# One decoder layer on eight cores: q and k projected without the rotation, ten early matmuls of zeros in place of three, clears moved to VectorE

## The chip, the cores and the metric

The kernel runs on the eight cores of one Trainium2 chip, two dies of four cores. Each core takes its eighth of the batches and a copy of all weights, and no core waits for another. The time is device microseconds of the slowest core. A core has five engines that work through their own lists in order: TensorE (PE; its weight loads are PEld), VectorE (DVE), ScalarE (ACT), GpSimd (POOL) and SyncE (SP), which only issues DMAs here. They meet at semaphores.

## What is computed

`x` and `ctx` are 64 sequences of 64 tokens with 128 features. With `ln(x) = (x - mean) / sqrt(var + 1e-5)`, the layer is:

```python
def rope(x):                        # x: (B, H, T, D); the angle depends on the HEAD, not on the token
    freqs = arange(H)[:, None] * inv_freq[None, :]
    sin, cos = sin(freqs)[:, None, :], cos(freqs)[:, None, :]
    x1, x2 = x[..., ::2], x[..., 1::2]
    return stack([x1 * cos - x2 * sin, x1 * sin + x2 * cos], -1).reshape(x.shape)

q, k, v = heads(ln(x) @ w_qkv + b_qkv)              # 16 heads of depth 8
scores = einsum('bhtd,bhsd->bhts', rope(q), rope(k)) / sqrt(8)
x = x + merge(softmax(scores) @ v) @ w_fc + b_fc
r[t] = 0.9 * r[t-1] + ctx[t] * ctx[t]               # over the tokens
x = x + ln(x) * r
h = ln(x)
e = argmax(relu(h @ W1 + b1) @ W2 + b2)             # one of 8 experts per token
x = x + h @ expert_W[e] + expert_b[e]
```

Within a head q and k are turned by the same angles, so their product is the product of the unturned ones.

## The kernel before

A core has 8 sequences, that is four tiles (t = 0 to 3) of 128 token rows (two sequences) by 128 features. The work is written out by hand: for each engine a list of stages, each for one tile, in the order in which that engine runs them. Nothing reorders them. A stage waits on semaphores first and then issues.

The start of the program, which the change touches:

- **SP** issues the loads one behind the other: x of tile 0 (L198), the q and k columns of `w_qkv` (L199), their bias (L200), x of tile 1 (L201), the `lower` table (L202), the v columns (L203), x of tiles 2 and 3 (L204, L205), the context C (L206), the `shift` table (L208, behind a wait for a clear), `late`, `w_fc` and the rest. ScalarE's queue issues `early` (L746): the identity, and cos and sin by column.
- **PE** multiplies zeros (`keep_warm`, L922, tile `still`) to stay busy: 16 and 3 matmuls of 256 columns at the start, and groups of three at fixed places later. Then it transposes tile 0 (`xT_turn`, L971), projects q and k (`project`, L982 for the weights, L988 for the bias row), projects v (L1006), transposes the heads (`qkT_turn`, L1021), multiplies the v bias (`bias_v`, L962), transposes tile 1, and then comes `decay_sum` (L958): the decayed sum of `kv` = ctx * ctx for all four tiles in one matmul. Behind it in PE's list stand the q and k projections of tile 1, and then `scores(0)` (L1027).
- **VectorE** computes mean and variance (L445, L451), normalizes (L456), and turns the weights: `rotate` and `rotated` (L403, L405, L411) multiply the q and k columns of the weights by cos and sin into `w_rot`, since a turn of the output is a turn of the weights' columns; `rotate_bias` (L419, L421, L427) does the same for the bias of k. `lo_q` and `lo_k` (L467) write what the 16-bit copies of q and k leave over.
- **GpSimd** clears buffers (`clear`, L232 to L240; `pads`, L244 to L251), sets ones in V (L257), takes the root of each variance (`root1`, L343 and L346: two instructions a tile), turns the bias of q (`rotate_bias`, L268 to L274), squares the context (`square_ctx`, L335, which makes `kv`), and splits the biases into three 16-bit parts (`bias_rows`: L192, L282, L192, L287, for the projections of tiles 2 and 3; `expert_bias` behind it).
- **ScalarE** copies out of PSUM: `xT`, the 16-bit parts of q and k (L774), V, `qkT` (L787).

Then the attention of the four tiles, the context gate and the experts follow, interleaved, with PE nearly always busy from 13 us on.

Of the kernel before, what the change touches and what calls it, by code (L numbers as in the profile page):

```python
# [50 lines left out]
WARM_RUN = 3  # L51


def decoder_layer(nc, x, ctx_in, w_qkv, b_qkv, w_fc, b_fc, w1, b1, w2, b2, ew, eb, early, late_consts, lower, shift, out):
# [5 lines left out]
    with ExitStack() as stack:  # L60
        def sb(name, shape, dt=F32):
            return stack.enter_context(nc.sbuf_tensor(name, shape, dt))
# [8 lines left out]
        early_sb = sb("early_sb", [P, 3 * P])  # L71
        ident, cos, sin = early_sb[:, 0:P], early_sb[:, P:2 * P], early_sb[:, 2 * P:3 * P]
# [16 lines left out]
        b_sb = sb("b_sb", [BPARTS, 2 * P])
        b_cos = sb("b_cos", [BPARTS, 2 * P])  # L90
        b_sin = sb("b_sin", [BPARTS, 2 * P])
        b_rot = sb("b_rot", [P, 2 * P])
# [76 lines left out]
        names = ("one_zero pad_b pad_shift pad_ffn pad_mT pad_rows eps still id16 ones v_zero v_ones w_parts w_rot w_v bq_cos bq_sin bq_rot bk_parts bk_rot one b_above b_rest b_rows bv_ps b_out o_above o_rest o_rows b2_above b2_rest b2_rows eb_above eb_rest eb_rows eb_all kv rs_ps rs "  # L169
# [6 lines left out]
        def row(ap):  # L176
            return ap.rearrange("(a n) -> a n", a=1)
# [49 lines left out]
        def _(pool):  # L227
            g = nc.gpsimd

            def clear(_):  # L230
# [8 lines left out]
                g.memset(shift_sb[:, :, :].rearrange("p g k -> p (g k)").bitcast(F32), 0.0).then_inc(S["pad_shift"], 1)  # L239
                g.memset(V[:, :, :, :].rearrange("p t a c -> p (t a c)").bitcast(F32), 0.0).then_inc(S["v_zero"], 1)  # L240

            def pads(_):
# [4 lines left out]
                g.memset(w2_sb[:, :], 0.0).then_inc(S["pad_ffn"], 1)
                g.memset(b_rows[:, :].bitcast(F32), 0.0).then_inc(S["pad_rows"], 1)
                g.memset(o_rows[:, :].bitcast(F32), 0.0).then_inc(S["pad_rows"], 1)
                g.memset(b2_rows[:, :].bitcast(F32), 0.0).then_inc(S["pad_rows"], 1)  # L250
                g.memset(eb_all[:, :, :].rearrange("p e n -> p (e n)").bitcast(F32), 0.0).then_inc(S["pad_rows"], 1)  # L251
# [9 lines left out]
            def rotate_bias(_):  # L261

                pool.wait_ge(b_in, 16)
                pool.wait_ge(early_in, 16)
                swap = b_sb[:, 0:P].rearrange("p (m e) -> p m e", e=2)
                turned = b_sin[:, 0:P].rearrange("p (m e) -> p m e", e=2)
                signed = sin[0:BPARTS, :].rearrange("p (m e) -> p m e", e=2)
                g.tensor_tensor(b_cos[:, 0:P], b_sb[:, 0:P], cos[0:BPARTS, :], ALU.mult).then_inc(S["bq_cos"], 1)  # L268
                for e in range(2):
                    g.tensor_tensor(turned[:, :, e], swap[:, :, 1 - e], signed[:, :, e], ALU.mult).then_inc(S["bq_sin"], 1)  # L270
                pool.wait_ge(S["bq_cos"], 1)
                pool.wait_ge(S["bq_sin"], 2)
                pool.wait_ge(S["pad_b"], 1)
                g.tensor_tensor(b_rot[0:BPARTS, 0:P], b_cos[:, 0:P], b_sin[:, 0:P], ALU.add).then_inc(S["bq_rot"], 1)  # L274

            def bias_rows(_):
                pool.wait_ge(S["bq_rot"], 1)
                pool.wait_ge(S["bk_rot"], 1)
# [7 lines left out]
                pool.wait_ge(S["pad_rows"], 4)  # L286
                g.tensor_tensor(b_rows[0:BPARTS, :], b_rest[:, :], b_above[:, 1, :], ALU.subtract).then_inc(S["b_rows"], 1)  # L287

            def expert_bias(_):
# [101 lines left out]
        def _(dve):  # L391
            v = nc.vector

            def rotate(qk):

                if qk == 0:
                    dve.wait_ge(w_in, 16)
                    dve.wait_ge(early_in, 16)
                cols = slice(P * qk, P * qk + P)
                swap = w_sb[:, cols].rearrange("p (m e) -> p m e", e=2)  # L400
                turned = w_sin[:, cols].rearrange("p (m e) -> p m e", e=2)
                signed = sin.rearrange("p (m e) -> p m e", e=2)
                v.tensor_tensor(w_cos[:, cols], w_sb[:, cols], cos, ALU.mult).then_inc(S["w_parts"], 1)  # L403
                for e in range(2):
                    v.tensor_tensor(turned[:, :, e], swap[:, :, 1 - e], signed[:, :, e], ALU.mult).then_inc(S["w_parts"], 1)  # L405

            def rotated(qk):

                cols = slice(P * qk, P * qk + P)
                dve.wait_ge(S["w_parts"], 3 * qk + 3)  # L410
                v.tensor_tensor(w_rot[:, cols], w_cos[:, cols], w_sin[:, cols], ALU.add).then_inc(S["w_rot"], 1)  # L411

            def rotate_bias(_):

                dve.wait_ge(b_in, 16)
                swap = b_sb[:, P:].rearrange("p (m e) -> p m e", e=2)
                turned = b_sin[:, P:].rearrange("p (m e) -> p m e", e=2)
                signed = sin[0:BPARTS, :].rearrange("p (m e) -> p m e", e=2)
                v.tensor_tensor(b_cos[:, P:], b_sb[:, P:], cos[0:BPARTS, :], ALU.mult).then_inc(S["bk_parts"], 1)  # L419
                for e in range(2):  # L420
                    v.tensor_tensor(turned[:, :, e], swap[:, :, 1 - e], signed[:, :, e], ALU.mult).then_inc(S["bk_parts"], 1)  # L421

            def rotated_bias(_):

                dve.wait_ge(S["bk_parts"], 3)
                dve.wait_ge(S["pad_b"], 1)
                v.tensor_tensor(b_rot[0:BPARTS, P:], b_cos[:, P:], b_sin[:, P:], ALU.add).then_inc(S["bk_rot"], 1)  # L427
# [484 lines left out]
        def _(pe):  # L912
# [276 lines left out]
            warm_d(1)  # L1189
# [150 lines left out]
```

## Time and profile before

| | |
|---|---|
| three runs | 59.80, 59.91, 60.04 us (median 59.91) |
| the profiled execution | 59.88 us |
| its slowest core (core 1) | span 58.1 us, so 1.78 us lie outside the span |
| spans of cores 0 to 7 | 57.7, 58.1, 57.7, 56.7, 56.7, 56.7, 56.1, 58.0 us |
| mean granted TensorE clock, cores 0 to 7 | 0.921, 0.922, 0.941, 0.968, 0.970, 0.966, 0.983, 0.923 |
| busy on core 1 | PE 82%, DVE 68%, POOL 60%, ACT 48% |

The granted clock is the share of TensorE's full clock that the chip allowed: 1.00 is 2.4 GHz, 0.50 is 1.2 GHz. Cores differ in it within one execution, and the time is that of the slowest. All rows are of core 1 where no other core is named; us count from the first instruction of the core.

### The profile page before, as it was taken

To read this page: it belongs to the slowest core of one execution; us is meant where nothing else is said; L and a number is where in the kernel's file an instruction comes from. 1 tells how busy PE (TensorE), PEld (TensorE's weight loads), DVE (VectorE), ACT (ScalarE), POOL (GpSimd) and SP (SyncE) were. 2 spreads that over 40 slices of the span, in tenths; PEclk is the share of its full clock that TensorE was granted. 3 is DMA by queue.
4 is the path that set the end of the run, shared out by engine and by line. 5 is a ranking of instruction groups with operands and counts; after the bars stand their busy time and mean duration, and the time that the engine had idled before them with its cause. 6 is when DMAs were issued, how large, how long until landed. Compare 5 with 4: busy or idle time off the path is not lost.

```text
span 58.1 us, 1674 instructions; the slowest of 8 cores (56.1 to 58.1 us)
## 1 busy us (share of the span) xinstructions
PE 47.5 (82%) x617; PEld 32.7 (56%) x617; DVE 39.4 (68%) x139; ACT 28.1 (48%) x77; POOL 35.0 (60%) x77
## 2 busy tenths in 40 slices
PE   2994449999999999989989899899599986998000
PEld 1772238665776877767776576657284524445000
DVE  1034994440089294689856999896998788899940
ACT  1620132336149699949988645960143704940000
POOL 6949729998988940986098994107542384483000
PEclk9999975555899999999999999999999999999975
DMA  0363761002910000000000000000000000001102
GB/s 0 121 200 110 176 121 16 22 2 48 291 34 0 0 0 11 0 0 0 17 6 6 0 0 11 0 0 0 0 0 11 0 0 0 0 0 45 45 25 65
DMA packets 4014, 2.01 MB, mean 35 GB/s; under 512 B 768, under 2 KB 4006, under 8 KB 4006
## 3 DMA queue, kind: packets, MB, share of 16 engines
q1 hardware_dynamic: 3862, 1.71, 11.6%
q10 hardware_dynamic: 144, 0.20, 1.0%
q8 instruction: 5, 0.08, 0.6%
q14 instruction: 3, 0.02, 0.2%
HBM read 1.64 MB, written 0.26 MB: 33 GB/s over the span
## 4 chain that ended last, share of the span: by engine, by line
PE 32%; DVE 29%; ACT 13%; POOL 9%; issue 7%; DMA 5%; POOLq 0%; DVEq 0%; ACTq 0%
DMA X<-in_x_dram 5%; DVE mine L572 5%; POOL rstd L346 4%; PE ps_d L922 4%; ACT ET L802 3%; ACT EH L811 3%; DVE st L445 3%; POOL EL L329 3%; PE ps_d L958 3%; PE ps_k L1021 2%; PE ps_q L1006 2%; DVE O L606 2%; ACT parts L774 2%; DVE xn L538 2%; POOL ve L343 2%
## 5 line engine op out<-in xcount | busy, mean ns | idle before, releaser
L343 POOL TENSOR_TENSOR ve<-mv,eps_sb 128x1 f32<-128x1 f32 x12 | 3.2, 270 | 9.2 <-DVE mv L451 9.2
L922 PE MATMUL ps_d<-still 128*128 128x256 f16 x37 | 7.7, 364 | 1.1 <-DVE still L430 1.1
L346 POOL TENSOR_TENSOR rstd<-ve,half 128x1 f32<-128x1 f32 x12 | 6.7, 562 | 0.9
L329 POOL TENSOR_TENSOR EL<-ET,EH 128x512 f16<-128x512 f32 x3 | 3.9, 1295 | 4.0 <-ACT ET L802 2.2
L922 PEld LDWEIGHTS ps_d<-still 128*128 128x128 f16 x37 | 4.3, 128 | 2.5 <-DVE still L430 1.1
L497 DVE TENSOR_REDUCE mx<-ps_s 128x8 f32<-128x512 f32 x8 | 5.3, 684 | 0.1
L802 ACT ACTIVATE ET<-ps_e 128x512 f32<-128x512 f32 x8 | 4.9, 612 | 0.7 <-PE ps_e L1081 0.6
L811 ACT ACTIVATE EH<-ps_e 128x512 f16<-128x512 f32 x8 | 4.7, 605 | 0.3 <-PE ps_e L1081 0.3
L787 ACT COPY qkT<-ps_k 128x1024 f16<-128x1024 f16 x4 | 4.0, 1005 | 1.1 <-PE ps_k L1021 0.9
L1154 PE MATMUL ps_s<-ew_sb,x3T 128*128 128x512 f32 x8 | 4.1, 592 | 0.0
L467 DVE TENSOR_TENSOR parts<-ps_q,parts 128x256 f16<-128x256 f32 x4 | 1.6, 409 | 3.6 <-ACT parts L774 3.6
L476 DVE TENSOR_TENSOR V<-ps_q,V 64x128 f16<-64x128 f32 x8 | 2.4, 300 | 2.3 <-ACT V L783 2.1
L1061 PE MATMUL ps_e<-qkT 32*64 32x64 f16 x128 | 3.5, 194 | 0.0
L1061 PEld LDWEIGHTS ps_e<-qkT 32*64 32x64 f16 x128 | 2.6, 107 | 1.2 <-issue 0.6
L774 ACT CAST parts<-ps_q 128x256 f16<-128x256 f32 x4 | 1.5, 372 | 3.5 <-PE ps_q L988 3.5
L783 ACT CAST V<-ps_q 64x128 f16<-64x128 f32 x8 | 2.3, 284 | 1.8 <-PE ps_q L1006 1.7
L353 POOL TENSOR_TENSOR pairs<-late 128x256 f32<-128x256 f32 x3 | 2.2, 722 | 1.6 <-ACT late L836 1.4
L467 DVE TENSOR_TENSOR parts<-ps_k,parts 128x256 f16<-128x256 f32 x4 | 1.7, 420 | 2.1 <-ACT parts L774 2.1
L1081 PE MATMUL ps_e<-mT,shift_sb 128*128 128x128 f16 x32 | 3.1, 219 | 0.0
L1027 PE MATMUL ps_s<-qkT 32*64 32x64 f16 x128 | 3.0, 196 | 0.1
L483 DVE TENSOR_TENSOR EL<-ET,EH 128x512 f16<-128x512 f32 x4 | 2.9, 736 | 0.0
L1021 PE MATMUL ps_k<-id,parts 128*128 128x128 f16 x32 | 2.9, 243 | 0.0
(155 smaller groups left out, 136.5 us busy)
## 6 DMA issues: line engine op xcount, KB each, us to landing
ew_sb<-in_L_ffn_expert_W_dram SPq DMA_DIRECT2D x1, 512.0 KB, 5.0
X<-in_x_dram SPq DMA_DIRECT2D x4, 64.0 KB, 3.0
C<-in_ctx_dram SPq DMA_DIRECT2D x1, 256.0 KB, 4.4
out_dram<-O SPq DMA_DIRECT2D x4, 64.0 KB, 1.6
early_sb<-in_early_dram ACTq DMA_DIRECT2D x1, 192.0 KB, 3.1
w_sb<-in_L_attn_w_qkv_dram SPq DMA_DIRECT2D x1, 128.0 KB, 3.0
late_sb<-in_late_dram SPq DMA_DIRECT2D x1, 68.0 KB, 3.8
w_sb<-in_L_attn_w_qkv_dram SPq DMA_DIRECT2D x1, 64.0 KB, 3.3
```

Of the source, the lines that this page charges most:

```text
L329: g.tensor_tensor(EL[:, t, jj, :, :], ET[:, t, jj, :, :], EH[:, t, jj, :, :], ALU.subtract).then_inc(S[f"low{jj}"], 1)
L343: g.tensor_tensor(ve[:, n - 1, t, :], mv[:, n - 1, t, 1:2], eps_sb[:, :], ALU.add).then_inc(S[f"ve{n}"], 1)
L346: g.tensor_tensor(rstd[:, n - 1, t, :], ve[:, n - 1, t, :], half[:, :], ALU.pow).then_inc(S[f"rstd{n}"], 1)
L467: v.tensor_tensor(mine[:, :, lo_slots, :], src, mine[:, :, hi_slots, :], ALU.subtract).then_inc(S[f"lo_{name}"], 1)
L497: v.tensor_reduce(mx[:, t, jj, :], ps_s[jj][:, :].rearrange("p (h s) -> p h s", s=T), AX_X, ALU.max).then_inc(S[f"mx{jj}"], 1)
L787: sc.copy(qkT[:, t, :, :, :].rearrange("p q g t -> p (q g t)"), ps_k16).then_inc(S["qkT"], 1)
L802: sc.activation(ET[:, t, jj, :, :].rearrange("p g t -> p (g t)"), ps_e[jj][:, :], ACT.Exp, scale=SCALE).then_inc(S[f"exp{jj}"], 1)
L811: sc.activation(EH[:, t, jj, :, :].rearrange("p g t -> p (g t)"), ps_e[jj][:, :], ACT.Exp, scale=SCALE).then_inc(S[f"high{jj}"], 1)
L922: mm(ps[:, 0:WARM_COLS], still[:, 0:P], still[:, :], start=True, stop=True)
L1021: last = nc.tensor.transpose(ps_k16[:, at:at + P], src, id16[:, :])
L1061: last = mm(ps_e[jj][T * h2:T * h2 + T, at:at + T], qkT[rows, t, 1, g, tok], qkT[rows, t, 0, g, tok], start=(g == 0 and b == 0), stop=Fals ...
L1154: return mm(y, x3T[:, t, :], ew_sb[:, es, :].rearrange("p e n -> p (e n)"), start=False, stop=True)
```

## The change

- The turn of the weights and of both biases is gone from VectorE and GpSimd. `project` multiplies with the weights and the bias as they are loaded (`w_sb`, `b_sb`), and waits for their loads. `early` is cut to the identity (64 KB in place of 192 KB).
- The second group of zero matmuls ahead of the first transpose has ten in place of three (`warm_l`), so 26 in place of 19 stand there.
- Nine clears (1357 columns of 4 bytes in all) run on VectorE between `still` and the first statistics, and one (`eb_all`, 512 columns) between `mean1(0)` and `norm1(0)`. GpSimd has neither `pads` nor the clears of the q and k bias and of `shift_sb`.
- On SP the load of `shift` moves from behind C to ahead of x of tile 3. The load of the q and k bias waits for VectorE's first clear.
- On GpSimd `bias_rows` now stands ahead of `square_ctx`.

The core of the diff (clears, names and the turned weights' own functions left out):

```diff
+WARM_LOAD = 10
...
         def _(sp):
...
-            sp.dma_start(b_sb[:, :], row(b_qkv[0:2 * P]).to_broadcast([BPARTS, 2 * P])).then_inc(b_in, 16)
+            sp.wait_ge(S["pad_b"], 1)
+            sp.dma_start(b_sb[0:BPARTS, :], row(b_qkv[0:2 * P]).to_broadcast([BPARTS, 2 * P])).then_inc(b_in, 16)
...
             sp.dma_start(X[:, 2, :], x_t[2]).then_inc(x_in[2], 16)
+            sp.wait_ge(S["pad_shift"], 1)
+            sp.dma_start(shift_sb[0:2 * QUADS, :, :], shift).then_inc(shift_in, 16)
             sp.dma_start(X[:, 3, :], x_t[3]).then_inc(x_in[3], 16)
             sp.dma_start(C[:, :, :], ctx_all).then_inc(c_in, 16)
-            sp.wait_ge(S["pad_shift"], 1)
-            sp.dma_start(shift_sb[0:2 * QUADS, :, :], shift).then_inc(shift_in, 16)
...
             root1(0)
-            rotate_bias(0)
             root1(1)
-            pads(0)
             root1(2)
+            bias_rows(0)
             square_ctx(0)
-            bias_rows(0)
             expert_bias(0)
...
             still_zero(0)
+            clear(0)
             stats1(0)
             mean1(0)
+            clear_eb(0)
             norm1(0)
-            rotate(0)
-            rotate_bias(0)
-            rotated(0)
-            rotate(1)
             stats1(1)
             mean1(1)
-            rotated_bias(0)
-            rotated(1)
             stats1(2)
             stats1(3)
             mean1(2)
...
-            act.dma_start(early_sb[:, :], early).then_inc(early_in, 16)
+            act.dma_start(ident, early[:, 0:P]).then_inc(early_in, 16)
...
                     if t == 0:
-                        pe.wait_ge(S["w_rot"], qk + 1)
+                        pe.wait_ge(w_in, 16)
...
-                    mm(ps, xT[:, t, :], w_rot[:, cols], start=True, stop=False)
+                    mm(ps, xT[:, t, :], w_sb[:, cols], start=True, stop=False)
...
-                        last = mm(ps, one_row[:, :], b_rot[:, cols], start=False, stop=True)
+                        last = mm(ps, one_row[:, :], b_sb[:, cols], start=False, stop=True)
...
+            warm_l = keep_warm(ps_d, lambda t: t, (WARM_LOAD, WARM_LOAD))
...
             warm_d(0)
-            warm_d(1)
+            warm_l(1)
             xT_turn(0)
```

GpSimd's list from the root of tile 0 (`ve`, `rstd`) to the split of the expert bias, before:

```order
L343 TENSOR_TENSOR ve<-mv,eps_sb 128x1
L346 TENSOR_TENSOR rstd<-ve,half 128x1
L268 TENSOR_TENSOR b_cos<-b_sb,early_sb 3x128
...
L251 MEMSET eb_all 128x512
L343 TENSOR_TENSOR ve<-mv,eps_sb 128x1
L346 TENSOR_TENSOR rstd<-ve,half 128x1
L335 TENSOR_TENSOR kv<-C 128x512
L192 TENSOR_SCALAR b_above<-b_rot,lower_sb 3x256
L282 TENSOR_TENSOR b_rest<-b_rot,b_above 3x256
L192 TENSOR_SCALAR b_above<-b_rest,lower_sb 3x256
L287 TENSOR_TENSOR b_rows<-b_rest,b_above 3x256
L192 TENSOR_SCALAR eb_above<-eb_sb,lower_sb 24x128
```

The same piece of GpSimd's list now, from the root of tile 0:

```order
L310 TENSOR_TENSOR ve<-mv,eps_sb 128x1
L313 TENSOR_TENSOR rstd<-ve,half 128x1
L310 TENSOR_TENSOR ve<-mv,eps_sb 128x1
L313 TENSOR_TENSOR rstd<-ve,half 128x1
L310 TENSOR_TENSOR ve<-mv,eps_sb 128x1
L313 TENSOR_TENSOR rstd<-ve,half 128x1
L186 TENSOR_SCALAR b_above<-b_sb,lower_sb 3x256
L248 TENSOR_TENSOR b_rest<-b_sb,b_above 3x256
L186 TENSOR_SCALAR b_above<-b_rest,lower_sb 3x256
L253 TENSOR_TENSOR b_rows<-b_rest,b_above 3x256
L302 TENSOR_TENSOR kv<-C 128x512
L186 TENSOR_SCALAR eb_above<-eb_sb,lower_sb 24x128
```

The three roots stand in a row, and the square of the context has moved behind the four instructions of `bias_rows`.

TensorE's list from the first zero matmuls to the sum over the context (`ps_d<-kv`), now; before it was the same with x19 in its first row and `w_rot`, `b_rot` for `w_sb`, `b_sb`:

```order
L864 MATMUL ps_d<-still 128x256 x26
L913 MATMUL ps_q<-ident,xn 128x128
L864 MATMUL ps_c<-still 128x256 x3
L924 MATMUL ps_q<-w_sb,xT 128x128
L930 MATMUL ps_q<-b_sb,one_row 128x128
L924 MATMUL ps_k<-w_sb,xT 128x128
L930 MATMUL ps_k<-b_sb,one_row 128x128
L864 MATMUL ps_d<-still 128x256 x3
L948 MATMUL ps_q<-w_v,xT 64x64 x4
L864 MATMUL ps_d<-still 128x256 x3
...
```

The sum over the context keeps its place ahead of the projections of tile 1.

## Rows read from the trace of the kernel before

**Rows 1.** The page, core 1: TensorE's granted clock in 40 slices, in tenths of full.

```profile
PEclk9999975555899999999999999999999999999975
```

**Rows 2.** TensorE of core 1, in time: start, us, engine, line, work, [idle before].

```profile
1.06 4.01 PE L922 MATMUL ps_d<-still 128*128 128x256 f16 x19 [1.06 <-DVE still L430]
5.81 0.30 PE L971 MATMUL ps_q<-early_sb,xn 128*128 128x128 f32 x1 [0.74 <-DVE xn L456]
5.94 0.49 PE L922 MATMUL ps_c<-still 128*128 128x256 f16 x3
7.43 0.49 PE L982 MATMUL ps_q<-w_rot,xT 128*128 128x128 f32 x2 [1.00 <-DVE w_rot L411]
8.71 0.80 PE L982 MATMUL ps_k<-w_rot,xT 128*128 128x128 f32 x2 [0.56 <-DVE w_rot L411]
9.72 0.85 PE L922 MATMUL ps_d<-still 128*128 128x256 f16 x3
13.52 1.74 PE L958 MATMUL ps_d<-kv,late_sb 128*128 128x512 f32 x2
15.09 0.39 PE L982 MATMUL ps_q<-w_rot,xT 128*128 128x128 f32 x2
```

**Rows 3.** VectorE of core 1, in time, same columns.

```profile
0.84 0.17 DVE L430 MEMSET still<- 128x128 f32 x1 [0.84 <-PEq L1326]
3.65 0.30 DVE L445 BATCH_NORM_STATS2 st<-X 128x6 f32<-128x128 f32 x1 [2.65 <-DMA X<-in_x_dram]
5.21 0.45 DVE L456 TENSOR_SCALAR xn<-X,mv,rstd 128x128 f32<-128x128 f32 x1 [1.04 <-POOL rstd L346]
8.97 0.15 DVE L451 BATCH_NORM_AGGREGATE mv<-st 128x2 f32<-128x6 f32 x1
```

**Rows 4.** SP's issues of core 1, in time; then L205 alone, to its landing.

```profile
3.87 0.44 SPq L205 DMA_DIRECT2D X<-in_x_dram  x1
...
4.83 0.53 SPq L208 DMA_DIRECT2D shift_sb<-in_shift_dram  x1
...
DMA to landing us min/median/max: 2.8/2.8/2.8
```

**Rows 5.** GpSimd of core 1, in time, same columns.

```profile
8.35 0.35 POOL L343 TENSOR_TENSOR ve<-mv,eps_sb 128x1 f32<-128x1 f32 x1 [1.25 <-DVE mv L451]
10.71 0.19 POOL L343 TENSOR_TENSOR ve<-mv,eps_sb 128x1 f32<-128x1 f32 x1
11.50 1.04 POOL L335 TENSOR_TENSOR kv<-C 128x512 f32<-128x512 f32 x1
12.52 0.93 POOL L192 TENSOR_SCALAR b_above<-b_rot,lower_sb 3x256 bf16<-3x256 f32 x1
15.94 0.59 POOL L192 TENSOR_SCALAR eb_above<-eb_sb,lower_sb 24x128 bf16<-24x128 f32 x1
```

**Rows 6.** TensorE of core 6, in time, same columns.

```profile
1.06 4.24 PE L922 MATMUL ps_d<-still 128*128 128x256 f16 x19 [1.06 <-DVE still L430]
12.13 1.12 PE L958 MATMUL ps_d<-kv,late_sb 128*128 128x512 f32 x2 [0.66 <-POOL kv L335]
13.09 0.38 PE L982 MATMUL ps_q<-w_rot,xT 128*128 128x128 f32 x2
```

**Rows 7.** Core 1 by stretch: busy PE, PEld, DVE, ACT, POOL; granted clock; DMA.

```profile
8.00:9.00 1.00, 0.44 (x3) 0.30 (x2) 0.97 (x7) 0.66 (x3) 0.57 (x2) 0.56 0.46 101
14.00:15.00 1.00, 1.00 (x2) 0.34 (x1) 0.00 (x0) 0.03 (x1) 0.90 (x2) 0.53 0.75 192
```

**Rows 8.** Core 4 by stretch, same columns.

```profile
8.00:9.00 1.00, 0.49 (x3) 0.49 (x4) 1.00 (x7) 0.65 (x3) 0.77 (x2) 0.94 0.43 92
12.00:13.00 1.00, 1.00 (x7) 0.49 (x6) 0.06 (x1) 0.66 (x1) 1.00 (x2) 0.86 0.05 2
```

**Rows 9.** All cores: span and mean granted clock (cores 1 and 6).

```profile
core 1: 58.1 us, clock 0.922
...
core 6: 56.1 us, clock 0.983
```

More of the change, by code:

```diff
@@ L68, in sem @@
             return stack.enter_context(nc.semaphore(name))
-        early_sb = sb("early_sb", [P, 3 * P])
-        ident, cos, sin = early_sb[:, 0:P], early_sb[:, P:2 * P], early_sb[:, 2 * P:3 * P]
+        ident = sb("ident", [P, P])[:, :]
         late_sb = sb("late_sb", [P, P + EXPERTS])
@@ L84, in decoder_layer @@
         w_sb = sb("w_sb", [P, 3 * P])
-        w_cos = sb("w_cos", [P, 2 * P])
-        w_sin = sb("w_sin", [P, 2 * P])
-        w_rot = sb("w_rot", [P, 2 * P])
         w_v = sb("w_v", [P, 2, T])
[L89 to L92, printed above, removed]
+        b_sb = sb("b_sb", [P, 2 * P])
         b_above = sb("b_above", [BPARTS, 2, 2 * P], BF16)
@@ L168, in decoder_layer @@
             "w_in", "wv_in", "early_in", "b_in", "lower_in", "shift_in", "c_in", "late_in", "fc_in", "ffn_in", "eb_in", "ew_in", "out_done"))
-        names = ("one_zero pad_b pad_shift pad_ffn pad_mT pad_rows eps still id16 ones v_zero v_ones w_parts w_rot w_v bq_cos bq_sin bq_rot bk_parts bk_rot one b_above b_rest b_rows bv_ps b_out o_above o_rest o_rows b2_above b2_rest b2_rows eb_above eb_rest eb_rows eb_all kv rs_ps rs "
+        names = ("pad_b pad_shift pad_mT pad_ffn pad_rows pad_eb one_zero eps still id16 ones v_zero v_ones w_v one b_above b_rest b_rows bv_ps b_out o_above o_rest o_rows b2_above b2_rest b2_rows eb_above eb_rest eb_rows eb_all kv rs_ps rs "
                  "st1 mv1 ve1 rstd1 xn1 xT_ps xT q_ps k_ps hi_q hi_k lo_q lo_k v_ps v_up v_down vl_up vl_down qkT_ps qkT "
@@ L259, in v_ones, with bias_rows @@
                     pool.wait_ge(S["v_ones"], h2 + 1)
-            def rotate_bias(_):
+            def bias_rows(_):
                 pool.wait_ge(b_in, 16)
[L264 to L278, printed above, removed]
                 pool.wait_ge(lower_in, 16)
-                take(g, b_rot[0:BPARTS, :], b_above, 0, BPARTS).then_inc(S["b_above"], 1)
+                take(g, b_sb[0:BPARTS, :], b_above, 0, BPARTS).then_inc(S["b_above"], 1)
                 pool.wait_ge(S["b_above"], 1)
-                g.tensor_tensor(b_rest[:, :], b_rot[0:BPARTS, :], b_above[:, 0, :], ALU.subtract).then_inc(S["b_rest"], 1)
+                g.tensor_tensor(b_rest[:, :], b_sb[0:BPARTS, :], b_above[:, 0, :], ALU.subtract).then_inc(S["b_rest"], 1)
                 pool.wait_ge(S["b_rest"], 1)
@@ L285, in bias_rows @@
                 pool.wait_ge(S["b_above"], 2)
-                pool.wait_ge(S["pad_rows"], 4)
+                pool.wait_ge(S["pad_rows"], 3)
                 g.tensor_tensor(b_rows[0:BPARTS, :], b_rest[:, :], b_above[:, 1, :], ALU.subtract).then_inc(S["b_rows"], 1)
@@ L300, in expert_bias @@
                 pool.wait_ge(S["eb_rows"], 1)
+                pool.wait_ge(S["pad_eb"], 1)
                 g.tensor_tensor(eb_all[0:rows, :, :], eb_rows[:, :].unsqueeze(1).to_broadcast([rows, EXPERTS, P]),
@@ L392, in _ @@
             v = nc.vector
[L394 to L427, printed above, removed]
             def still_zero(_):
                 v.memset(still[:, :].bitcast(F32), 0.0).then_inc(S["still"], 1)
+            def clear(_):
+                v.memset(b_sb[:, :], 0.0).then_inc(S["pad_b"], 1)
+                v.memset(shift_sb[:, :, :].rearrange("p g k -> p (g k)").bitcast(F32), 0.0).then_inc(S["pad_shift"], 1)
+                v.memset(w1_sb[:, :], 0.0).then_inc(S["pad_ffn"], 1)
+                v.memset(b1_sb[:, :], 0.0).then_inc(S["pad_ffn"], 1)
+                v.memset(w2_sb[:, :], 0.0).then_inc(S["pad_ffn"], 1)
+                v.memset(mT[:, :, :, :].rearrange("p t j k -> p (t j k)").bitcast(F32), 0.0).then_inc(S["pad_mT"], 1)
+                v.memset(b_rows[:, :].bitcast(F32), 0.0).then_inc(S["pad_rows"], 1)
+                v.memset(o_rows[:, :].bitcast(F32), 0.0).then_inc(S["pad_rows"], 1)
+                v.memset(b2_rows[:, :].bitcast(F32), 0.0).then_inc(S["pad_rows"], 1)
@@ L432, in out_bias, with clear_eb @@
+            def clear_eb(_):
+                v.memset(eb_all[:, :, :].rearrange("p e n -> p (e n)").bitcast(F32), 0.0).then_inc(S["pad_eb"], 1)
             def out_bias(_):
@@ L986, in stage @@
                             pe.wait_ge(S["one"], 1)
-                            pe.wait_ge(S[("bq_rot", "bk_rot")[qk]], 1)
-                        last = mm(ps, one_row[:, :], b_rot[:, cols], start=False, stop=True)
+                            pe.wait_ge(b_in, 16)
+                        last = mm(ps, one_row[:, :], b_sb[:, cols], start=False, stop=True)
                     else:
```

11 lines of the change are left out of this document (removed).

## The prediction, made before the changed kernel was run

> **What bounds the kernel now.** I read the spans of the cores first, since the time is that of the slowest, then TensorE's clock, then each engine's list over the first 17 us, the only part that the change touches.
>
> Core 1 spans 58.1 us and core 6 56.1 us, at a mean clock of 0.922 and 0.983 [rows 9]. The page shows where the clock is low: four slices of 1.45 us near 0.5, from about 8 to 15 us, and never again before the end [rows 1]. By stretches it is exact enough to date it. Core 1 has 0.56 in its ninth us and 0.53 in its fifteenth [rows 7]: a us is a mix of 1.00 (2.4 GHz) and 0.50 (1.2 GHz), so the clock fell at 8.12 and rose at 14.94, a low stretch of 6.8 us. Core 4 has 0.94 and 0.86 at its two edges [rows 8]: fell at 8.88, rose at 12.28, 3.4 us. By their mean clocks (0.921 to 0.941 against 0.966 to 0.970) cores 0, 2 and 7 are like core 1 and cores 3 and 5 like core 4; core 6, at 0.983, has no such stretch. What PE did before the fall on core 1: it waited 0.74 for the normalized tile, 1.00 for the turned weights of q and 0.56 for those of k [rows 2].
>
> The price of the low clock is in two pairs. The sum over the context took 1.57 us to the next matmul on core 1 (13.52 to 15.09), and 0.96 on core 6 (12.13 to 13.09) [rows 2, 6]. The k projection's first part took 0.80 low, the q projection's 0.49 high [rows 2]. Both say that 39% of a low stretch of dense work is lost. From 13 us on PE hardly idles, so a loss there goes to the end: core 1 starts the sum 1.39 us after core 6, loses 0.6 on it, and ends 2.0 us later.
>
> So the path at the start is: x lands, is normalized, PE projects q and k as soon as VectorE has turned the weights, and works through to the sum over the context. GpSimd's `kv` is the other input of that sum. On core 6, which PE reached early, it was `kv` that came last: PE idled 0.66 for it [rows 6]. On core 1 `kv` was ready at 12.52 [rows 5] and PE came at 13.52 [rows 2], so there `kv` had 1.0 us of slack.
>
> **The projections of tile 0.** They lose the waits for `w_rot`. The normalized tile is there at 5.66 [rows 3]. Ahead of its transpose stand 7 more zero matmuls. They cost at most 4.24 / 19 = 0.22 us each at the low rate [rows 6], 1.56 us, and by the price above some 0.14 at the high rate, 0.95. The 19 end at 5.07 on core 1 [rows 2], so the 26 end between 6.0 and 6.6, and the transpose, at 5.81 before, comes 0.2 to 0.8 later. From the transpose to the end of PE's work ahead of the q projection was 5.81 to 6.43 (7.43 less the 1.00 of waiting). So q starts at 6.6 to 7.2 in place of 7.43 and k half a us behind it, at 7.1 to 7.8 in place of 8.71: 0.9 to 1.6 us ahead. I take the middle, 1.2. That is no gain yet; it counts only if the sum over the context starts earlier.
>
> **The clears.** The nearest row is `still`: 0.17 us for 128 columns [rows 3], 1.33 ns a column with its fixed part. 1357 columns then take at most 1.8 us, from 1.0 to 2.8, and VectorE waits for x until 3.65 [rows 3]: nothing, with 0.85 of cover. `clear_eb` takes 0.68 by the same row and lies in the 1.04 us in which VectorE waits for the root [rows 3]: nothing. The load of the bias waits for a clear that ends at about 1.35, and it was issued behind two others anyway: nothing. If the cover were gone, each would delay the first tile by its excess.
>
> **SP's list.** `shift` takes 0.53 of SP's time [rows 4] and now stands ahead of x of tile 3, which is issued at 3.87 + 0.55 = 4.4 in place of 3.87 and lands 2.8 later [rows 4], at 7.2. With 128 KB less in flight it may be 0.3 less. This load has a new follower. VectorE's list has the statistics of tiles 2 and 3 ahead of `mean1(2)`, and that ahead of `lo_q(0)`. Before, the weight turns kept VectorE busy until the x's were long there: `mean1(2)` ran at 8.97 [rows 3]. Now it runs at 7.2 + 0.30 + 0.15 = 7.7.
>
> **GpSimd's list, the term that decides.** A root takes 0.79 to the next instruction (10.71 to 11.50) [rows 5]. So `root1(2)` ends at 7.7 + 0.1 + 0.8 = 8.6, where it ended at 11.50 before; 2.9 us gained from `pads`, `rotate_bias` and VectorE. But `bias_rows` now stands ahead of the square. Its four instructions took 12.52 to 15.94 = 3.42 us [rows 5], though they have only 3 partitions. The square takes 11.50 to 12.52 = 1.02. So `kv` is ready at 8.6 + 3.42 + 1.02 = 13.05, where it was ready at 12.52. The bounds: 12.75 if x lands 0.3 earlier, 13.5 if VectorE gets in the way. On that last, a row: the `ve` of tile 1 took 0.35 beside VectorE's sum of two SBUF tensors (L427), the next took 0.19 [rows 5].
>
> The Trainium skill has a rule for this (SBUF — State Buffer, "Who interferes with whom"): VectorE and GpSimd share one pair of ports, a VectorE instruction with two SBUF inputs or in a two-port mode holds it, and whoever comes first holds it for its whole instruction. By that rule the trace agrees, and `norm1(1)`, now beside `bias_rows`, could hold the chain up by its own length, 0.45 by the row at 5.21, which would move the forecast to 61.4. By the same page a clear on VectorE does not contend.
>
> **PE ahead of the sum.** Core 6 came to it at 12.13 - 0.66 = 11.47 at the high clock. With k 1.2 us ahead PE comes at about 10.3. It then waits for `kv` until 13.05: 2.75 us idle. Behind it in PE's list stand the projections of tile 1 and all scores, so nobody can use the time. Nothing else than `kv` sets the start of the sum in any core, as it hangs on SP and GpSimd alone. With the high clock the rest is core 6's, 56.1 - 12.13 = 43.97 us: a span of 57.0, 1.1 under core 1's.
>
> **The clock.** A wait of 2.75 us is longer than the 1.00 and 0.56 after which seven cores fell, and four times the 0.66 through which core 6 kept its clock. So I expect the fall on most cores, between 11.5 and 15 us. Before, the low stretch covered 8 to 15 us, where PE waited part of the time; now it covers dense work. If it lasts 3.4 us it costs 0.39 x 3.4 = 1.3. If it lasts 6.8 us from about 12, it covers 13.05 to 18.8 and costs 0.39 x 5.75 = 2.2. Half of the cores had the long one, and the slowest of eight counts, so I take the long one. Sum: 57.0 + 2.2 = 59.2 of span, plus the 1.8 us outside it (59.88 - 58.1) = **61.0 us**. The profiled execution stands at the median (59.88 against 59.91), so nothing is scaled.
>
> **The rivals.**
> - *The clock holds.* The zero matmuls and the projections without gaps keep PE busy until 10, and core 6 shows that a wait for `kv` need not lower the clock. Then 57.0 + 1.8 = **58.8 us**, faster by 1.1. It needs a wait nearer to core 6's, that is `kv` at 12 or sooner. Against it: `bias_rows` alone takes 3.4. Chance 0.22.
> - *A short low stretch in every core.* 57.0 + 1.3 + 1.8 = 60.1, down to 59.6 where part of it falls into the wait itself: **60.0 us**, no change. For it: three cores had the short one, and dense work at 13 us should bring the clock back. Chance 0.22.
> - *GpSimd's chain is longer than its rows.* Ports or a late x put `kv` at 13.5 or behind, and the low stretch is long: **61.5 us** or more. Chance 0.08.
> - The forecast, 60.4 to 61.7: chance 0.48. That the change doesn't do what it says can be left out: the lists show the new order.
>
> **How the numbers follow.** A measurement of this kernel tells about 0.5% (0.3 us) from no change, so same is 59.6 to 60.2. Slower: the forecast, the last rival and 0.05 of the short stretch, 0.61. Same: the rest of it, 0.17. Faster: 0.22. The range of 8 in 10 leaves out most of the clock's holding and the far end: 59.2 to 62.0.
>
> **What would show it.** In the changed profile: GpSimd's square of the context starts near 12.0 and ends near 13.05, with `bias_rows` directly ahead. PE shows an idle time of 2 to 3 us before the sum over the context, with `kv` as releaser, on all cores. k is projected at 7.1 to 7.8. The granted clock is 1.00 from 8 to 11 us and 0.50 in a stretch that begins in 11.5 to 15. Core spans spread by the length of that stretch. It is wrong if the square runs at 10 or 11, if the clock stays at 1.00 through the wait, or if cores with a low stretch behind 13 us end no later than those without.

## The result and the profile after

| | before | after |
|---|---|---|
| median | 59.85 us | 61.82 us |
| lowest and highest (four runs each) | 59.61, 60.04 | 61.62, 61.95 |
| ratio | | 1.035 [1.030, 1.040] |
| profiled execution | 59.88 us | 61.62 us |
| its slowest core | core 1, span 58.1 | core 3, span 59.8 |

The changed kernel is slower by 3.5%, 2.0 us. The forecast was 61.0 us, its range 59.2 to 62.0. The spans now differ by 3.1 us; these are the slowest core and the two that kept their clock as long as TensorE worked (span and mean granted clock, after; before in [rows 9]):

```profile
core 3: 59.8 us, clock 0.943
...
core 5: 57.4 us, clock 0.987
core 6: 56.7 us, clock 0.991
```

The page's row of the granted clock, of core 3, in 40 slices of 1.5 us, against [rows 1]:

```profile
PEclk9999999965555999999999999999999999999999
```

The low slices have moved from 8 to 15 us to about 12 to 19. TensorE of core 3, after (start, us, engine, line, work, [idle before]); the row of 26 zero matmuls, the transpose and k answer to [rows 2]:

```profile
1.05 5.21 PE L864 MATMUL ps_d<-still 128*128 128x256 f16 x26 [1.05 <-DVE still L360]
6.10 0.27 PE L913 MATMUL ps_q<-ident,xn 128*128 128x128 f32 x1
...
7.34 0.39 PE L924 MATMUL ps_k<-w_sb,xT 128*128 128x128 f32 x2
...
10.56 0.33 PE L913 MATMUL ps_q<-ident,xn 128*128 128x128 f32 x1
13.45 2.07 PE L900 MATMUL ps_d<-kv,late_sb 128*128 128x512 f32 x2 [2.57 <-POOL kv L302]
15.32 0.63 PE L924 MATMUL ps_q<-w_sb,xT 128*128 128x128 f32 x2
```

q and k come without a wait and early, and it is of no use: behind the transpose of tile 1 PE stands still for 2.57 us. GpSimd of core 3 over that stretch, same columns, against [rows 5]:

```profile
8.10 0.19 POOL L310 TENSOR_TENSOR ve<-mv,eps_sb 128x1 f32<-128x1 f32 x1 [1.43 <-DVE mv L397]
8.37 0.55 POOL L313 TENSOR_TENSOR rstd<-ve,half 128x1 f32<-128x1 f32 x1
8.91 0.99 POOL L186 TENSOR_SCALAR b_above<-b_sb,lower_sb 3x256 bf16<-3x256 f32 x1
9.98 0.66 POOL L248 TENSOR_TENSOR b_rest<-b_sb,b_above 3x256 f32<-3x256 f32 x1
10.74 0.92 POOL L186 TENSOR_SCALAR b_above<-b_rest,lower_sb 3x256 bf16<-3x256 f32 x1
11.74 0.66 POOL L253 TENSOR_TENSOR b_rows<-b_rest,b_above 3x256 bf16<-3x256 f32 x1
12.37 1.03 POOL L302 TENSOR_TENSOR kv<-C 128x512 f32<-128x512 f32 x1
```

Four instructions of three partitions, 3.46 us, stand between the root of tile 2 and `kv`. The root itself waited for VectorE's statistics, and they for x of tile 3. SP's issues of core 3, and the answer for line 202 alone:

```profile
4.38 0.39 SPq L202 DMA_DIRECT2D X<-in_x_dram  x1
...
DMA to landing us min/median/max: 3.2/3.2/3.2
```

It was issued at 4.4, as forecast, but took 3.2 us where x of tile 3 had taken 2.8 [rows 4]. VectorE of core 3, same columns as TensorE:

```profile
2.41 0.06 DVE L372 MEMSET b_rows<- 128x4 f32 x1
2.82 0.29 DVE L391 BATCH_NORM_STATS2 st<-X 128x6 f32<-128x128 f32 x1 [0.35 <-DMA X<-in_x_dram]
...
3.39 0.48 DVE L376 MEMSET eb_all<- 128x512 f32 x1
4.37 0.35 DVE L402 TENSOR_SCALAR xn<-X,mv,rstd 128x128 f32<-128x128 f32 x1 [0.50 <-POOL rstd L313]
...
7.65 0.29 DVE L391 BATCH_NORM_STATS2 st<-X 128x6 f32<-128x128 f32 x1 [1.49 <-DMA X<-in_x_dram]
7.86 0.17 DVE L397 BATCH_NORM_AGGREGATE mv<-st 128x2 f32<-128x6 f32 x1
```

The clears end before x of tile 0 lands, with 0.35 us to spare. Core 3 by stretch, after (columns as in [rows 7]):

```profile
11.00:12.00 1.00, 0.00 (x0) 0.00 (x0) 0.00 (x0) 0.19 (x1) 0.92 (x2) 1.00 0.01 0
12.00:13.00 1.00, 0.00 (x0) 0.00 (x0) 0.00 (x0) 0.00 (x0) 1.00 (x2) 0.71 0.33 86
...
19.00:20.00 1.00, 1.00 (x21) 0.78 (x20) 0.72 (x3) 0.79 (x3) 0.76 (x2) 0.88 0.00 0
```

0.71 in the thirteenth us is 0.58 us at half, a fall at 12.4; 0.88 in the twentieth is 0.24 at half, a rise at 19.2: a low stretch of 6.8 us, of which the wait covers 1.0 and dense work the rest. The waits for `kv` on cores 0 to 7 are 1.49, 2.35, 2.49, 2.57, 2.67, 2.31, 1.64 and 2.66 us. Cores 0, 1, 2, 4 and 7 have a low stretch of about 3.4 us, cores 5 and 6 none.

### The profile page after: what moved, and what is told of

The parts are those of the page before. It is cut to its first block, busy times and chain, and to the rows that moved or that the text cites. A ratio compares the mean times of both kernels' runs of the same rounds, so it can differ in the third digit from the quotient of the medians.

```text
span 59.8 us, 1669 instructions; the slowest of 8 cores (56.7 to 59.8 us)
## 1 busy us (share of the span) xinstructions
PE 48.0 (80%) x624; PEld 33.7 (56%) x624; DVE 39.2 (66%) x137; ACT 28.1 (47%) x77; POOL 31.1 (52%) x63
## 4 chain that ended last, share of the span: by engine, by line
PE 26%; DVE 23%; POOL 16%; ACT 13%; issue 7%; SPq 5%; DMA 5%; POOLq 0%; DVEq 0%; ACTq 0%
DMA X<-in_x_dram 5%; DVE mine L518 5%; POOL rstd L313 4%; PE ps_d L900 3%; ACT ET L744 3%; ACT EH L753 3%; POOL b_above L186 3%; POOL EL L296 3%; DVE st L391 2%; DVE O L552 2%; ACT parts L716 2%; DVE xn L484 2%; POOL ve L310 2%; POOL kv L302 2%; PE ps_q L948 2%
## 5 line engine op out<-in xcount | busy, mean ns | idle before, releaser
L864 PEld LDWEIGHTS ps_d<-still 128*128 128x128 f16 x44 | 5.0, 123 | 2.6 <-DVE still L360 1.0
L900 PE MATMUL ps_d<-kv,late_sb 128*128 128x512 f32 x2 | 2.1, 1138 | 2.6 <-POOL kv L302 2.6
L969 PEld LDWEIGHTS ps_s<-qkT 32*64 32x64 f16 x128 | 2.2, 115 | 1.3 <-issue 0.4
L707 ACT COPY xT<-ps_q 128x128 f32<-128x128 f32 x4 | 1.1, 265 | 3.9 <-PE ps_q L913 3.9
```

Of the source, the lines that this page charges most:

```text
L864: mm(ps[:, 0:WARM_COLS], still[:, 0:P], still[:, :], start=True, stop=True)
L900: mm(ps_d[:, :], decay, kv[:, :, :].rearrange("p t d -> p (t d)"), start=True, stop=True).then_inc(S["rs_ps"], 1)
L969: return mm(ps[tok, at:at + T], qkT[rows, t, 0, g, tok], qkT[rows, t, 1, g, tok], stop=False, skip_group_check=True, **how)
```

## The experiments

My theory: `bias_rows` ahead of the square makes the sum over the context late, and the wait for it also lowers the clock just where dense work begins. The rivals: the clears on VectorE, the later x of tile 3, or the zero matmuls cost it, and the wait is harmless. All diffs are against the changed kernel where nothing else is said. The runs fall into three sets, each beside runs of the kernel before: the two swaps on GpSimd, zeros in the wait and three zeros alone (before 59.68), then the sum later, the square first with three zeros, the clears back and the bias of v (59.98), then the last three (59.74). A difference of under 0.3 us between two sets says nothing.

### The square first

```diff
             root1(2)
-            bias_rows(0)
             square_ctx(0)
+            bias_rows(0)
```

> The changed kernel with one edit: square_ctx stands ahead of bias_rows on GpSimd again. Theory (kv behind bias_rows starves PE and the clock falls in the wait): kv is ready when C has landed, about 9.3 + 1.0 = 10.3 us, PE no longer waits over 0.5 us for it, the clock mostly stays at 1.00 from 8 to 20 us, the sum over the context starts at 10.5 to 11 us and the time is 57 us (56.5 to 58.5), under both kernels. Rival (the clears, the ten zero matmuls or the moved shift load cost the time): it stays within 0.5 us of 61.8.

Measured: **57.16 us** (57.03 to 58.49), 4.7 under the changed kernel and 2.5 under the one before. GpSimd and TensorE of core 0 in this kernel:

```profile
8.64 1.04 POOL L302 TENSOR_TENSOR kv<-C 128x512 f32<-128x512 f32 x1
```

```profile
6.57 0.42 PE L913 MATMUL ps_q<-ident,xn 128*128 128x128 f32 x1
...
11.09 0.30 PE L913 MATMUL ps_q<-ident,xn 128*128 128x128 f32 x1 [0.31 <-DVE V L422]
11.22 1.08 PE L900 MATMUL ps_d<-kv,late_sb 128*128 128x512 f32 x2
...
13.13 0.78 PE L969 MATMUL ps_s<-qkT 32*64 32x64 f16 x32
```

`kv` is there at 9.68, 1.5 us before PE wants it. In this profile no core waits for it, and none has a clock under 0.982. Two lines in another order hold the whole loss and the gain that it hid.

### The other order in the kernel before

The same swap the other way, in the kernel before, which keeps its rotation, its three zero matmuls and its clears:

```diff
             root1(2)
+            bias_rows(0)
             square_ctx(0)
-            bias_rows(0)
```

> The kernel before with one edit: bias_rows ahead of square_ctx on GpSimd, nothing else of the change. Theory: kv moves from 12.5 to 12.5 + 3.4 = 15.9 us, PE waits over 2 us for it, and the time is 62 to 64 us. Rival (the order on GpSimd matters only together with the other edits): within 0.5 us of 59.9.

Measured: **63.83 us** (63.52 to 64.08), 4.1 over the kernel before. The page's clock and TensorE of core 3 (span 62.3):

```profile
PEclk9999965555555599999999999999999999999999
```

```profile
13.24 0.48 PE L971 MATMUL ps_q<-early_sb,xn 128*128 128x128 f32 x1
15.99 2.08 PE L958 MATMUL ps_d<-kv,late_sb 128*128 128x512 f32 x2 [2.27 <-POOL kv L335]
```

The order alone costs 4.1 us here and 4.7 there. On core 3 the clock had fallen before the wait and did not come back through it: nine slices are low or partly low. On cores 0, 4 and 6 it was back at 1.00 from 13 to 15 us and fell a second time at 15.4 to 15.8.

### Zeros in the wait

24 zero matmuls between the transpose of tile 1 and the sum fill the wait and nothing else; `kv` stays late.

```diff
+            warm_f = keep_warm(ps_d, lambda t: t, (24, 24))
...
             xT_turn(1)
+            warm_f(1)
             decay_sum(0)
```

> The changed kernel with 24 more zero matmuls of 256 columns in PE's list right ahead of the sum over the context, where PE waits for kv. kv stays at 13.0 to 13.4 us. This takes the clock's part of the loss away and leaves the wait's. Theory: 24 x 0.11 = 2.6 us fill the wait, the clock stays at 1.00, the sum starts when kv is there, and the time is 59.3 us (58.8 to 59.9); so 2.2 to 2.5 us of the 61.8 are the clock. Rival (the clock does not fall because of this wait, or the low stretch costs little): within 0.5 us of 61.8.

Measured: **59.91 us** (59.80 to 59.93). Every core is at 1.00 from 8 to 21 us. TensorE of core 5 (span 58.1) in this kernel:

```profile
10.71 2.78 PE L864 MATMUL ps_d<-still 128*128 128x256 f16 x24
13.56 1.13 PE L900 MATMUL ps_d<-kv,late_sb 128*128 128x512 f32 x2
```

This splits the loss. The low clock costs some 61.82 - 59.91 = 1.9 us, or more, since the zeros delay some cores. The late `kv` at a high clock, with that delay in it, costs 59.91 - 57.16 = 2.75 us. The time is 0.6 over the middle of what was expected, at the upper end of the range. One part is the filling: core 1 reached the zeros at 11.23 and the sum at 13.85, where `kv` was ready at 13.33, so they delayed the sum there by 0.5. On core 5 they did not; what came on top there is in the last section.

### The sum later

```diff
             xT_turn(1)
-            decay_sum(0)
             project_q(1)
             project_k(1)
             scores(0)
+            decay_sum(0)
```

> The changed kernel with the sum over the context (decay_sum) behind scores(0) in PE's list; GpSimd's order stays, bias_rows ahead of square_ctx. kv stays at 13.0 to 13.4 us. Theory: PE runs the projections of tile 1 and the scores of tile 0 in the time in which it waited, the scores start at 11.5 to 12.5 us, under 1 us of waiting is left, the clock stays, and the time is 57.5 us (56.8 to 58.5). Rival (PE would wait for something else there, the bias rows or the expert bias, as GpSimd's chain is late for all): over 59.5.

Measured: **57.92 us** (57.87 to 57.96), 0.965 [0.960, 0.969] of before. TensorE of core 5 (span 56.1) in this kernel:

```profile
12.32 0.78 PE L969 MATMUL ps_s<-qkT 32*64 32x64 f16 x32
13.54 1.12 PE L900 MATMUL ps_d<-kv,late_sb 128*128 128x512 f32 x2 [0.45 <-POOL kv L302]
```

`kv` is as late as before and the wait for it is 0.45: the work that stood behind the sum had not needed it. A late input and a wait in PE's list are two things, and either can be mended.

### Three zero matmuls in place of ten

```diff
-WARM_LOAD = 10
+WARM_LOAD = 3
```

> The changed kernel with three early zero matmuls in place of ten. Theory: the first tile's projections come up to 0.8 us earlier and PE waits that much longer for kv, whose time hangs on SP and GpSimd alone: 61.8 us, within 0.4. Rival (the ten matmuls hold up the first tile and that reaches the end): 61.0 or less. Rival (they keep the clock up): 62.5 or more.

Measured: **61.20 us** (60.83 to 61.74), between the two expectations. TensorE of core 3 in this kernel:

```profile
8.75 0.45 PE L948 MATMUL ps_q<-w_v,xT 128*64 128x64 f32 x8 [1.41 <-DVE parts L413]
...
13.66 1.12 PE L900 MATMUL ps_d<-kv,late_sb 128*128 128x512 f32 x2 [2.65 <-POOL kv L302]
```

The transpose came 1.0 us sooner (5.08 against 6.10), and PE lost it at once: `lo_q(0)` stands behind `mean1(2)` in VectorE's list, and that waits for x of tile 3. The sum then waits for `kv` as before. So the 0.6 us cannot come from the start of the sum. No core of this profile has a low stretch over 3.5 us (core 3 has none, in spite of the 2.65), and the slowest spans 59.1 in place of 59.8. But the profile is of an execution of 60.92; in each of the other four some core has a mean clock of 0.932 to 0.943, as core 3 has with ten zeros. So what the seven zeros are worth here is not told apart from which cores happen to get the long stretch.

With the square first the same edit has an effect that can be followed:

```diff
-WARM_LOAD = 10
+WARM_LOAD = 3
...
-            bias_rows(0)
             square_ctx(0)
+            bias_rows(0)
```

> square_ctx ahead of bias_rows, and three early zero matmuls in place of ten: the price of the ten by themselves, without the wait for kv. In the run with ten (57.16) PE reached the first transpose at 6.57 us on the slowest core though the tile was there at 4.6. Theory: seven fewer let the transpose start at 5.0 to 5.3, which gives up to 1.0 us, but PE idles more between 5 and 9 us and the clock falls in some core as it did in the kernel before, which costs 1.3 or more: 57.5 to 59. Rival (the ten only delay): 56.2 to 56.7.

Measured: **56.77 us** (56.67 to 58.20), 0.945 [0.939, 0.951]. I had held that fewer zeros would let the clock fall; the rival was right. No core of the profile is under 0.977. One of the four executions, the one of 58.20, has a core at 0.957, but so has the kernel with ten zeros (58.49, a core at 0.956). TensorE of core 0 in this kernel:

```profile
4.84 0.30 PE L913 MATMUL ps_q<-ident,xn 128*128 128x128 f32 x1 [0.16 <-DVE xn L402]
...
9.81 0.38 PE L904 MATMUL ps_c<-wfc,bv_sb 128*3 128x128 f32 x2 [1.14 <-DMA b_fc_sb<-in_L_attn_b_fc_dram]
...
12.36 0.78 PE L969 MATMUL ps_s<-qkT 32*64 32x64 f16 x32
```

The transpose is 1.73 us sooner than at 6.57, the scores 0.77. The rest went into the wait for the bias of `w_fc`, a load, 1.14 us. On core 3, the slowest, there is no such wait: there 1.46 us went into the one for `lo_q(0)`.

### The clears back on GpSimd

With the square first, `pads` between `root1(1)` and `root1(2)` again (the clears of `b_sb` and `shift_sb` stay on VectorE):

```diff
             root1(1)
+            pads(0)
             root1(2)
-            bias_rows(0)
             square_ctx(0)
+            bias_rows(0)
...
             mean1(0)
-            clear_eb(0)
             norm1(0)
```

> square_ctx ahead of bias_rows, and the clears of w1, b1, w2, mT, the bias rows and eb_all back on GpSimd, between root1(1) and root1(2): the price of the move to VectorE. They took 9.28 to 10.71 = 1.4 us there. GpSimd idles 1.2 us between these roots now, so the square starts 0.2 to 0.5 later, at 9.0 to 9.7, still ahead of PE. Theory: no change against 57.16, within 0.3. Rival (the move was worth its 1.4 us): 58.0 or more.

Measured: **57.19 us** (57.11 to 58.88), 0.952 [0.943, 0.960], against 57.16 in the first set. Nothing beyond the 0.3 us between sets hangs on the place of the clears once the square is first; a second pair below narrows this.

### The bias of v behind the sum

To take PE off the load of the bias, with the square first and ten zeros:

```diff
             qkT_turn(0)
-            bias_v(0)
             xT_turn(1)
             decay_sum(0)
+            bias_v(0)
             project_q(1)
```

> square_ctx ahead of bias_rows, and bias_v behind the sum over the context in PE's list: PE waited there up to 0.6 us for the load of b_fc. Theory: the transpose of tile 1 hangs on VectorE's vl_down on most cores, so 0 to 0.3 us are gained: 57.0 (56.7 to 57.2). Rival (the wait for the load is on the path): 56.6 or less.

Measured: **57.61 us** (57.49 to 60.36), 0.959 [0.950, 0.967]: 0.45 slower than 57.16, and 0.42 slower than the 57.19 of the same set, not faster. TensorE of core 1, the slowest of the profile; it makes its first transpose at 6.55, where core 0 of the run with the square first made it at 6.57:

```profile
10.92 0.30 PE L913 MATMUL ps_q<-ident,xn 128*128 128x128 f32 x1 [0.62 <-DVE V L422]
11.06 1.08 PE L900 MATMUL ps_d<-kv,late_sb 128*128 128x512 f32 x2
12.07 0.38 PE L904 MATMUL ps_c<-wfc,bv_sb 128*3 128x128 f32 x2
...
13.47 0.78 PE L969 MATMUL ps_s<-qkT 32*64 32x64 f16 x32
```

`bias_v` had stood in front of a wait for VectorE's copy of V (0.31 there, 0.62 here) and covered part of it. Behind the sum it covers nothing and delays the projections: the sum starts 0.16 us sooner than at 11.22, the scores 0.34 later than at 13.13.

### The rotation alone, and the load of `shift`

First the removal of the rotation with the rest as it was: the square first, three zeros, clears on GpSimd as above, `shift` behind C. Then the same with the clears on VectorE. The edit on SP's list in both:

```diff
-            sp.wait_ge(S["pad_shift"], 1)
-            sp.dma_start(shift_sb[0:2 * QUADS, :, :], shift).then_inc(shift_in, 16)
             sp.dma_start(X[:, 3, :], x_t[3]).then_inc(x_in[3], 16)
             sp.dma_start(C[:, :, :], ctx_all).then_inc(c_in, 16)
+            sp.wait_ge(S["pad_shift"], 1)
+            sp.dma_start(shift_sb[0:2 * QUADS, :, :], shift).then_inc(shift_in, 16)
```

> The kernel before with the rotation taken out and nothing else of weight: square_ctx ahead of bias_rows, three early zero matmuls, the clears of w1, b1, w2, mT, the bias rows and eb_all on GpSimd, the shift load behind C. Theory (the missing rotation is what gains, the other parts are near zero or cost): 56.8 us (56.4 to 57.2), as with the clears on VectorE. Rival (the gain needs the moved clears, as GpSimd sets kv): 57.6 or more.

> square_ctx ahead of bias_rows, three early zero matmuls, and the shift load behind C as before, so that x of tile 3 is issued 0.45 us earlier. lo_q(0) stands behind the statistics of that tile on VectorE. Theory: the k path gains up to 0.4 us where x of tile 3 came last: 56.5 us (56.3 to 56.8). Rival (the turned copy of tile 0 comes last anyway): 56.8, no change.

Measured: **56.30 us** (56.16 to 56.52), 0.943 [0.939, 0.947], and **56.22 us** (56.15 to 56.47), 0.943 [0.939, 0.946]. Both are below what I had expected (56.8 and 56.5). The two don't differ, and they are of one set: the clears are worth nothing. Against 56.77 with `shift` ahead of x of tile 3, its place is worth 0.55 us as measured, and 0.3 if the 0.24 between the runs of before in the two sets is taken off. The sum in the second kernel, on core 0, 0.36 us sooner than with `shift` ahead of x of tile 3 (10.41); over the cores it starts at 9.69 to 10.44 in place of 10.10 to 10.67:

```profile
10.05 1.09 PE L900 MATMUL ps_d<-kv,late_sb 128*128 128x512 f32 x2
```

So the removal of the rotation alone (with the smaller `early` and two clears that stay on VectorE) is worth 59.74 - 56.30 = 3.4 us, and everything else in the change costs something or nothing. The second kernel is the fastest of the study.

### Both orders together

Three zeros, the square first, and the sum behind the scores, to see if the two mendings add:

> square_ctx ahead of bias_rows, three early zero matmuls, and the sum over the context behind scores(0) on PE. The sum (0.96 us on PE) leaves the way to the scores of tile 0 and comes back behind them. Theory: PE is dense there, so moving the sum gains nothing or up to 0.4 us by letting VectorE and ScalarE start on the scores earlier: 56.6 us (56.3 to 57.0).

Measured: **57.12 us** (57.04 to 57.18), 0.957 [0.955, 0.959]: 0.35 slower than 56.77, though its set had the faster runs of before; I had expected it 0.2 faster. TensorE of core 0 in this kernel:

```profile
10.49 0.49 PE L924 MATMUL ps_q<-w_sb,xT 128*128 128x128 f32 x2 [0.35 <-ACT xT L707]
```

Where `kv` is early, the sum is the very work that covers ScalarE's copy of the transposed tile. Without it PE waits the 0.35.

## Why the prediction was right, and where its terms were off

The sign, the mechanism and the place were as forecast. The median came 0.8 us above the number: inside the range of 59.2 to 62.0, but over the 60.4 to 61.7 that were given to the forecast itself, and in the times of the last rival (61.5 or more, chance 0.08), whose condition, `kv` at 13.5 or behind, no core quite met (13.49 at the latest).

- **The projections.** Forecast: k at 7.1 to 7.8; 7.34 on core 3. The transpose came 0.29 later than on core 1 before (6.10 against 5.81). That the gain counts only if the sum starts earlier was borne out: the changed kernel uses none of it.
- **The clears.** At nothing, with cover. On core 3 they ended 0.35 us before x of tile 0 landed, less than the 0.85 reckoned, since x came sooner (2.82 against 3.65). Their move back changed nothing twice (57.19 against 57.16, 56.30 against 56.22).
- **SP's list.** The issue at 4.4 was right. The landing was mis-sized: 3.2 us in place of 2.8 on core 3, so the statistics of tile 3 started at 7.65 in place of 7.2. I had taken one landing for all cores; they had 2.2 to 3.7 us (2.6 to 3.2 before), shorter than 2.8 on four of them and longer on four. `mean1(2)` follows 0.2 behind.
- **GpSimd's list, the deciding term.** `bias_rows` starts at 8.91, behind the root (forecast 8.6), takes 3.46 (3.42), the square 1.03 (1.02). Together the sum starts at 13.45 on core 3 in place of 13.05. Over the cores `kv` was ready at 12.05 to 13.49, against bounds of 12.75 to 13.5: cores 0 and 6, with the landings of 2.2 us, beat the lower one by 0.7. Core 3's 0.40 is the root's 0.31, 0.05 in the two durations, and 0.05 from the end of `kv` to the sum. The 0.31 is the landing's 0.45 less 0.14 that the steps from there to the root were shorter.
- **The port.** On the Trainium skill's rule (SBUF — State Buffer, "Who interferes with whom"), `norm1(1)` could have held `bias_rows` up by 0.45. On core 3 it ran at 8.85, when the first of the four started at 8.91, and that one took 0.99 where its like took 0.93 [rows 5]: 0.06, not 0.45. On cores 0, 2 and 5 GpSimd was first and the normalization took 0.67, 0.47 and 0.50 in place of 0.34; on cores 2 and 5 it was done 0.39 and 0.38 before GpSimd's instruction was, so there the trace does not show a wait for the whole of it.
- **The wait.** Forecast 2.75, and 2 to 3 on all cores. Six cores had 2.31 to 2.67, but cores 0 and 6 had 1.49 and 1.64: "on all cores" failed.
- **The clock.** Forecast: a fall on most cores, from 11.5 to 15, long on the slowest. Six of eight fell, the long one on core 3; in each of the other executions at least one core has the same mean clock, 0.942 or 0.943. Its price can be read apart. From the sum to the third transposed maximum core 6 took 20.14 - 12.13 = 8.01 us before, at a high clock; core 3 took 23.69 - 13.45 = 10.24. The difference is 2.23 where 2.2 was reckoned. The rows, TensorE of core 6 before and of core 3 after:

```profile
20.14 0.27 PE L1070 MATMUL ps_s<-early_sb,mx 128*8 128x128 f32 x1
```

```profile
23.69 0.27 PE L1012 MATMUL ps_s<-ident,mx 128*8 128x128 f32 x1
```

- **Behind it.** From there to the end core 6 took 35.96 before and core 3 takes 36.11: 0.15 more, where the forecast had put nothing. A wait of 0.24 for VectorE's `att`, new in the changed kernel, stands in that stretch. The rest at the high clock was itself mis-sized: cores 5 and 6 took 44.56 and 44.57 from the sum to the end, where 43.97 was put down. On core 6 the 0.60 are 0.41 up to the third transposed maximum (8.42 against 8.01) and 0.19 behind it. The 0.41 is the wait that the last section tells of; core 3 escapes it, as its normalization ran only at 18.90, after the low stretch had held PE back. That this term did not add to the slowest core was luck.

The miss adds up: `kv` 0.40, the tail 0.15, the clock 0.03, and the median over the profiled execution 0.20, together 0.8. The terms that were mis-sized are the landing of x of tile 3 and, smaller, the tail. As to the rivals: "the clock holds" is what cores 5 and 6 did, and they spanned 57.4 and 56.7 where 57.0 was reckoned; "a short stretch in every core" is what five did, at 57.9 to 59.1. The slowest of eight has to be forecast, and it had the long one.

The signs named beforehand that would have shown it wrong did not come, but one is weaker than it was put: cores with a low stretch did end later than those without, yet by 0.5 to 2.4 us, and part of that is their later `kv`.

## What to carry to other kernels

An instruction's cost on GpSimd is not told by its partitions: operations on 3x256 elements took 0.66 to 0.99 us each where one on 128x512 took 1.03, so put what another engine waits for ahead of small upkeep in the list, and look what each engine waits for next once a stall is taken away. A change of several parts has to be run part by part: here one removal was worth 3.4 us and a swap of two calls hid it with 4.7. A wait just ahead of dense work can be paid for twice, in its own length and in the clock of what follows; whether filling it, moving its work back or making its input early is best depends on what the moved work had covered.

## What was unexpected in the hardware

**The clock did not follow the wait's length.** Core 5 kept 1.00 through an idle time of 2.31 us, and core 6 through 1.64; core 0 fell after 1.49, the shortest of the eight. With three zeros core 3 kept it through 2.65. TensorE of core 5 after:

```profile
12.84 1.12 PE L900 MATMUL ps_d<-kv,late_sb 128*128 128x512 f32 x2 [2.31 <-POOL kv L302]
```

On cores 1, 4 and 7 the clock fell only at 13.9 to 14.2, when PE had been busy again for 0.6 to 1.3 us. What decides between no low stretch, 3.4 us and 6.8 us stays open. With the idle time gone the profiles show none in this stretch on any core, neither with zeros in the wait nor with the square first. With zeros in the wait no core of the four executions has a mean clock under 0.979; with the square first one core in one of four had 0.956 all the same, and no trace shows where it lost the clock.

**The long operation of GpSimd held VectorE up, elsewhere than I had looked.** On cores 5 and 6 the normalization of tile 2 took 0.70 and 0.71 us in place of 0.30, and PE waited 0.41 for the copy of V behind it. VectorE's normalization and GpSimd's spread of the expert bias, core 6 after:

```profile
14.43 1.89 POOL L268 TENSOR_TENSOR eb_all<-eb_rows,lower_sb 24x1024 bf16<-24x1024 bf16 x1
...
15.70 0.71 DVE L402 TENSOR_SCALAR xn<-X,mv,rstd 128x128 f32<-128x128 f32 x1
...
17.10 0.30 PE L913 MATMUL ps_q<-ident,xn 128*128 128x128 f32 x1 [0.41 <-DVE V L422]
```

GpSimd's instruction ends at 16.32 and the normalization at 16.41. On core 6 before, the spread ran from 17.91 and the same normalization took 0.30. By the rule of the Trainium skill named above (SBUF — State Buffer, "Who interferes with whom"), whoever holds the shared ports first makes the other wait, and here it was GpSimd: the trace agrees in who waits, but not in how long, since a wait for all of the 0.62 that were left would have brought 0.92 and not 0.71.

The run with zeros in the wait has both cases in one execution, with every clock at 1.00. The normalization of tile 2 on cores 5 and 7, where the spread ended at 17.75 and 17.25:

```profile
17.13 0.70 DVE L402 TENSOR_SCALAR xn<-X,mv,rstd 128x128 f32<-128x128 f32 x1
```

```profile
17.14 0.30 DVE L402 TENSOR_SCALAR xn<-X,mv,rstd 128x128 f32<-128x128 f32 x1
```

Cores 0, 2, 5 and 6 started it 0.53 to 0.62 before the end of the spread, took 0.61 to 0.70, and ended 0.08 or 0.09 behind the spread. From the sum to the end they took 44.3 to 44.5 us; the other four, with 0.30 to 0.34, took 44.0 to 44.2. So the collision costs a core about 0.2 to 0.5. No run moved the spread alone, so this is read from cores side by side, not tried.

The same is seen beside the square where the square is first. In the fastest kernel `norm1(1)` took 1.03 on core 2, where the square had started 0.09 before it, and 0.34 on core 0, where it started 0.31 behind it. There it costs PE little: its wait for the copy of V is 0.41 on core 2 and 0.31 on core 0.
